# A graph network layer on one core: the node work runs one block less ahead of the one-hot gather

**Profile.** One profiled execution on the slowest core, in us unless ns is written; L12 is line 12 of the kernel. 1 busy time (PEld: TensorE's weight loads), 2 busy tenths in 40 slices (PEclk: granted clock), 3 DMA queues, 4 the chain that ended last, 5 costly groups with the idle time before them and its releaser, 6 DMA issues. The chain is left out here.

```text
span 1595.6 us, 39103 instructions
## 1 busy us (share of the span) xinstructions
PE 1144.7 (72%) x7917; PEld 1051.0 (66%) x7918; DVE 1054.0 (66%) x4271; ACT 785.0 (49%) x1885; POOL 1135.7 (71%) x951
## 2 busy tenths in 40 slices
PE   3888898988889888889888898989998973000000
PEld 3788788878889767878777778888888873000000
DVE  6555556566657576767666667777667761777776
ACT  4333444334434265555545554555445531577776
POOL 5777777777777308888888888788888888444442
PEclk9977878799989888988888988899889986555555
DMA  4555555555555357777777777777777754888886
GB/s 115 146 149 149 149 152 157 154 149 149 150 147 148 90 159 144 143 141 156 146 138 150 141 144 149 140 137 142 135 138 147 135 94 37 237 257 253 260 256 183
DMA packets 303567, 246.02 MB, mean 154 GB/s; under 512 B 226426, under 2 KB 276874, under 8 KB 303522
## 3 DMA queue, kind: packets, MB, share of 16 engines
q1 hardware_dynamic: 160450, 148.47, 32.2%
q0 software_dynamic: 68768, 38.45, 21.9%
q10 hardware_dynamic: 74304, 58.54, 11.5%
HBM read 148.23 MB, written 77.92 MB: 142 GB/s over the span
## 5 line engine op out<-in xcount | busy, mean ns | idle before, releaser
L589 POOL DMA_INDIRECT table<-work,put_col x391 | 633.3, 1620 | 183.3 <-issue 110.2
L560 POOL DMA_INDIRECT work<-in_x,get_col x391 | 378.0, 967 | 113.6 <-issue 94.8
L1136 PE MATMUL tot_ps<-work 128*128 128x96 f32 x1918 | 302.4, 311 | 68.2 <-DVE nodes L919 66.4
L1136 PEld LDWEIGHTS tot_ps<-work 128*128 128x128 f32 x1918 | 272.6, 217 | 90.7 <-DVE nodes L919 74.0
L1158 PE MATMUL mid<-nodes,work 128*128 x1528 | 224.9, 313 | 0.0
L919 DVE TENSOR_TENSOR nodes<-nodes,tot_ps 128x192 f32 (+1 forms) x391 | 154.5, 395 | 100.7 <-PE tot_ps L1136 87.2
L1158 PEld LDWEIGHTS mid<-nodes,work 128*128 128x128 f32 x1528 | 218.6, 229 | 0.0
L663 ACT ACTIVATE work<-mid,w_col 128x96 f32<-128x96 f32 x391 | 98.9, 344 | 235.8 <-PE mid L1158 235.8
L711 ACT ACTIVATE nodes<-nodes,shift,rstd (+1 forms) x391 | 148.5, 458 | 103.2 <-DVE shift L1003 103.2
L599 POOL TENSOR_TENSOR work<-work 128x480 f32<-128x480 f32 (+1 forms) x79 | 93.8, 1188 | 132.5 <-DVE nodes L1047 106.2
L711 ACT ACTIVATE work<-nodes,shift,rstd 128x96 f32 (+1 forms) x391 | 148.5, 455 | 61.3 <-DMA out_h<-work 43.9
(11 more groups left out here) (84 smaller groups left out, 1569.4 us busy)
## 6 DMA issues: line engine op xcount, KB each, us to landing
table<-zeros ACTq DMA_DIRECT2D x160, 240.0 KB
work<-table SPq DMA_DIRECT2D x156, 240.0 KB, 2.9
work<-local_dram SPq DMA_DIRECT2D x78, 320.0 KB, 3.7
work<-in_src SPq DMA_DIRECT2D x78, 320.0 KB, 4.3
work<-in_edge_attr SPq DMA_DIRECT2D x78, 240.0 KB
work<-in_x SPq DMA_DIRECT2D x78, 240.0 KB
nodes<-work SPq DMA_DIRECT2D x78, 240.0 KB
out_h<-work ACTq DMA_DIRECT2D x78, 240.0 KB, 3.1
```

What stands on the lines that cost most here:

```text
L560: nc.gpsimd.indirect_dma_start(to[0:rows, s, g * D:(g + 1) * D], None, rows_of, bass.IndirectOffsetOnAxis(ap=get_col[0:rows, s, g:g + 1], ...
L589: nc.gpsimd.indirect_dma_start(into[q], bass.IndirectOffsetOnAxis(ap=put_col[0:rows, s, g:g + 1], axis=0), m.sums[0:rows, s, g * D:(g + 1) ...
L1136: ins = nc.tensor.matmul(tot_ps[k][:, j * D:(j + 1) * D], hot[g][0:rows, j * P:(j + 1) * P], F.msg[0:rows, s, g * D:(g + 1) * D], start=Tr ...
```

**Timings so far.**

| | before |
|---|---|
| median of 3 runs | 1590.44 us (1587.81 to 1590.6) |
| span of the profiled execution | 1595.6 us |
| PE busy | 1144.7 us (72%) |
| DVE busy | 1054.0 us (66%) |
| ACT busy | 785.0 us (49%) |
| POOL busy | 1135.7 us (71%) |
| instructions | 39103 |

**Reference program.**

```python
# inputs
src = randint(0, 50000);  dst = minimum((50000 * uniform ** 2).astype(int32), 49999)
o = argsort(dst); src, dst = src[o], dst[o]
# layer 0, edge_index = stack([src, dst])
ea = edge_attr @ W_edge.T + b_edge
aggr = segment_sum(relu(x[src] + ea), dst, N)
h = relu(((1 + eps) * x + aggr) @ W1.T + b1) @ W2.T + b2
x = layernorm(x + h)
# layer 1: here rows of x are read at dst (sorted) and added at src (random)
out = segment_sum(edge_weight[:, None] * x[dst], src, N)
x = layernorm(x + out)
```

**Change tried.** LEAD goes from 2 to 1, so AHEAD goes from 4 to 3. REACH = G * (LEAD + 1) - WIDE goes from 11 to 6 tiles: the first node tile of a window may lie at most that far past five times the block's number. All node stages, the load of x and the copy of x into `nodes` are placed one block nearer to the gather. The gather waits for one block fewer. The line of the columns for layer 1 (`layer1_columns`) moves with them.

```diff
     ENTRY = 8
     SPAN, FIT = G, G + 1
-    LEAD = 2
+    LEAD = 1
     REACH = G * (LEAD + 1) - WIDE
```

**Predicted.** The prediction took GpSimd's chain of indirect scatters to bound the second stage and subtracted one start step: 1590.44 - 4.9 = 1585.5 us, 8 times in 10 between 1582.5 and 1588.5 us.

**Outcome.** The kernel now needs 0.65% more time.

The kernel with a lead of one took 1603.72 us (median of 20 runs, 1596.22 to 1608.06), the kernel before 1592.59 us (20 runs, 1585.55 to 1599.12). The ratio is 1.0065 with a 95% interval of 1.005 to 1.0079: slower by 0.65%, some 11 us, where 5 us less were forecast. The two profiled executions have spans of 1595.6 and 1600.0 us; single executions of one kernel differ by several us, so the pair shows the kinds of change and less than the whole of their size.

A forecast was written before the change was run, and what follows sets the result against it.

The forecast's parts named there:

- What bounds the second stage: Second stage: the chain of 391 indirect scatters on GpSimd, 1.94 us each over 757.4 us, sets the pace of other engines.
- One step less at the start, 4.9 us: Start of the second stage: one node block fewer before the first gather, so the first scatter starts 4.9 us earlier.
- In the steady state the change moves nothing: Steady state of the second stage: each engine's order and the load-to-use distance stay, so no time is gained or lost.
- The way to the other side: Scatters overlap loads and stores differently and average 0.02 us more, 7.8 us in all: 1593.4 us; slower by over 0.2% 0.04.
- The stricter check: Check on the sorted targets: expected to pass, first node tile at most about 4 past 5b where 6 are allowed.

**Why the prediction was wrong.**

**What bounds the second stage: right.** The prediction took the chain of 391 indirect scatters on GpSimd as what sets the end. After the change VectorE waited 220.7 us for scatters to land (207.7 before), and the end of the chain moved the end of the kernel: the last scatter started at 1358.6 instead of 1353.4 us, and the stage behind it took 241.4 against 242.2 us.

**One step less at the start, 4.9 us: right.** The first scatter started at 590.8 instead of 596.0 us, 5.1 us earlier. The gain in time showed only where the scatters were not held up by VectorE's marks (below), and there it was 3.0 us, less than the 4.9 us forecast. Leads of three and four blocks cost 2.9 and 2.6 us a step in the median times, of which the first is within the noise.

**"In the steady state the change moves nothing": wrong, and this is the step that failed.** The order on each engine did stay the same. But the prediction gave a scatter a fixed duration, 391 times the same, and put at nothing what VectorE does to it. The stretch from first to last scatter grew from 757.4 to 767.8 us, the scatters' mean from 1620 to 1653 ns. The main cause of the slower kernel is that scatters are now held up longer while VectorE forms the one-hot marks with instructions that read two SBUF tensors; what scatters under the marks take beyond their usual 1.56 us summed to 25.3 us after the change and 10.3 us before. It is not that more of them start under the marks (81 against 80). After the change, in blocks 5 to 40 of the 79, the fourth of the five scatters of every second block started under the marks and took 2.2 to 2.9 us, mostly 2.32 us. That this is the cause and no coincidence was shown by forming the same marks from one SBUF tensor and a column of scalars: the changed kernel then took 1582.4 us instead of 1603.7 us, its scatter stretch 742.3 us, and of 100 scatters that started inside a run of marks none took more than 1.68 us. With the same marks in both, the kernel with a lead of one took 1582.4 us and the kernel with a lead of two 1585.4 us, with stretches of 742.3 and 741.9 us: a part of the small gain that was forecast was there, and the holds had eaten it and more.

The Trainium skill's page "SBUF — State Buffer", section "Who interferes with whom", says that a VectorE instruction with two SBUF inputs contends with a GpSimd instruction that reads SBUF, since the second input comes through an interface that both share; it calls the shared ports an exclusive lock and lets the order of issue decide who blocks. The trace agrees for the long scatters: one that started 0.86 us into a run of five marks ended 1.43 us after the run, and one that started just ahead of the second mark of its run 1.44 us after it. They were held for the rest of a run of instructions that stood back to back, and not for one instruction. It does not agree for all: of 81 scatters that started inside such a run, 19 took less than 1.6 us.

**The way to the other side.** The prediction named, as the strongest rival, scatters that average 0.02 us more, and 1593.4 us. Its size was near that of the profiled pair (10.4 us over 390 starts is 0.027 us each), though its time was 10 us short of the measured one, and the mechanism was not right: it spoke of overlap with loads and stores, while the loads were the same in the runs with one-input marks and the lengthening was gone. The nearness of the size is luck. With the mechanism unseen, slower got a chance of 0.04, and the range stopped at 1588.5 us.

**The stricter check: right.** The instructions and lines of the windowed path run after the change as before. The shorter wait and the stricter check alone, with the node work left four blocks ahead, took 1591.1 us against 1595.3 us (ratio 0.9979, 0.9958 to 1.0).

**What stays open.** Why a lead of one brings the long holds, and with them blocks that take 10.4 and 9.4 us in turn. It is not odd against even: a lead of three took 1594.9 us, with a stretch of 757.4 us. It is not the shorter wait, by the run just told. It is not the start alone: with the first scatter one step (6.9 us) later against the gather, the changed kernel took 1606.0 us and its stretch was 770.2 us. Nor is it the place against the marks alone: scatters that started 0.86 us into a run of five marks took 1.67 or 1.68 us before the change (five of them) and 2.32 us after it (twelve); why the same place costs 0.11 us in one kernel and 0.76 us in the other is the open question. The traces show one more difference in the steady state: in blocks 6 to 40, VectorE went on 3.10 us in the mean after a block's last scatter instruction had ended, when that scatter had landed, and over 3.6 us in 2 of 35 blocks, against 3.35 us and 12 of 35 before. The medians are equal (3.2 us), so it is the long waits that are missing. Whether that is a cause of the holds or comes from them is not shown; with one-input marks the changed kernel had 10 such waits in 35 blocks again, and its blocks took 9.6 and 9.5 us in turn. Nor does the profiled pair hold the whole loss: its spans differ by 4.4 us, the medians by 11.1 us.

**What to carry to other kernels.**

When GpSimd's indirect transfers bound a stage, look at their longest durations and at what VectorE runs as they start, not at the median: here 15 us hung on 19 of 391. Give VectorE instructions with two SBUF inputs beside such a chain one SBUF input where that is possible: that alone took the kernel before from 1592.0 to 1585.4 us, and the changed kernel from 1603.7 to 1582.4 us, where the shift of the schedule was to give 5 us. To break up their back-to-back runs may help too, but was not tried. A shift of a software pipeline that changes no order can still change how two engines hold each other up, so the saving of a prologue step should get a range as wide as these holds.

**What the runs showed of the hardware.**

- An indirect scatter of 128 rows of 96 floats takes GpSimd 1.56 us and 0.30 us to the next one; the lengthened ones took up to 2.92 us in the same trace.
- The long hold is not one instruction long: in all 19 scatters of 2.1 us or more it lasted to the end of a run of marks, 0.89 us and 1.45 us later in the two shown, though a new instruction of the run started every 0.34 us or so. Most scatters that start under such a run are held for less: 1.67 us in all from the same place in another kernel.
- With marks that read one SBUF tensor there is no such hold: 100 scatters that started inside a run of them took 1.56 to 1.68 us.
- With the long holds, blocks took 10.4 and 9.4 us in turn for some 35 blocks; leads of two and three had no such alternation, with 9.6 us a block, nor had the lead of one with one-input marks.
